# Layer 2's message loop: the experts' down products between the two batches of a lap, the up products at its end

## The chip, the core and the metric

The kernel runs on one core of one Trainium2 chip. TensorE does matrix products and transposes, VectorE (DVE in the rows) elementwise work, ScalarE (ACT) activations, GpSimd (POOL) starts the indirect DMAs that gather rows, and SyncE (SP) starts plain DMAs. Each engine runs its own list of instructions in order, and they meet through semaphores. The metric is the device time of one execution in microseconds (us); it was 18802.21 us before the change (median of three runs).

## The reference, cut to what matters

The model is a stack of four layers on 16384 tokens of 128 channels. The change touches only the second half of the third one (`L2_ffn`): attention over a graph of edges gives each token scores for four experts, and the experts are applied to every token.

```python
src = concatenate([edge_index[0], loops]); dst = concatenate([edge_index[1], loops])
e = leaky_relu(a_src[src] + a_dst[dst], negative_slope=0.2)
ee = exp(e - e_max[dst]); denom = segment_sum(ee, dst); alpha = ee / (denom[dst] + 1e-16)
agg = segment_sum(h[src] * alpha[:, :, None], dst).reshape(M, HEADS * NUM_EXPERTS) + b_gat
scores = _layernorm(agg, ln_gamma, ln_beta).reshape(M, HEADS, NUM_EXPERTS).mean(1)
...
for ei in range(NUM_EXPERTS):
    g = where(topk_i == ei, w, 0.0).sum(-1)
    hh = gelu(x @ W1[ei] + b1[ei])
    out = out + g[..., None] * (hh @ W2[ei] + b2[ei])
```

The experts' `hh @ W2 + b2` needs no scores, so the kernel computes it for all four experts while it goes through the edges, and only weighs and adds later.

## The kernel before

The kernel is a row of stages. In `layer2_ffn` the stage `gather_messages` (tag `l2m`) goes through the edges, sorted by destination, in batches of eight columns of 128 edges. One lap of its hardware loop (`turns_with_edges`) does two batches, which are called the first and the second batch here (k = 0 and k = 1). The steps are staggered: in the turn of batch n some engines work on n - 1 or n - 2.

For one batch the engines do this, in the order of their lists:

- VectorE: *sources* (L2406, which node each edge comes from, for GpSimd's gathers), *hot* (L2410, a matrix with a one where an edge meets its destination), *scores* (L2417 to L2424), *message* (L2429) and *summed* (L2443, eight small additions into `l2f_sums`, with an index loaded into a register for every second one).
- TensorE: *turned* (L2474, eight transposes of `hot`), *out* (L2492, eight products of `hot` and `message`, sixteen records in the trace), *at_destinations* (L2484, eight products of the turned `hot`, sixteen records; the index of every second one is loaded into a register ahead of it).
- ScalarE: *exp* (L2454, the exponential that `message` needs) and *hot_turned* (L2459, the copy of the transposes out of PSUM that `at_destinations` needs).
- GpSimd: eight gathers (L2388) a batch, after `sources` of that batch and `message` of the batch two before.

`turned` waits for `hot`; `out` waits for `message`; `message` waits for `exp`; `exp` waits for `shifted`, the last of the scores.

Beside this, `ExpertsAhead` (tag `l2x`) does the experts for one tile of 128 tokens in each lap, for 127 laps: *down* (L2288, eight products, sixteen records, the second layer for the present tile), then *up* (L2281, eight products, sixteen records, in two halves, the first layer for the next tile). ScalarE's *gelu* (L2298, eight activations) follows each half of `up` and writes what the next `down` reads. VectorE's *add_bias* (L2307) waits for `down`, adds a bias and writes the tile `l2x_done`, which SyncE stores. The second half of `up` waits for `add_bias` of the tile before it, since both use one PSUM bank. gelu and exp are in different tables of ScalarE, so each lap has two table loads of ScalarE (ACT_TABLE_LOAD).

The order in a lap is what `turns_with_edges` writes: a branch around both batches (`pair < needed`), and behind them a branch around the experts' part (`ahead`). TensorE's experts' part is `down` then `up`, ScalarE's is `gelu` of the next tile, VectorE's is `add_bias`; all three stand at the end of the lap.

The loop's count is fixed by the largest number of edges that could be padded in. Its laps are 3 to 265; laps 3 to 137 have batches, 3 to 129 have experts, and 128 laps at the end have neither: there each engine only takes its branches. After the loop TensorE does the last `down` and VectorE the last `add_bias`, and then the next stage begins.

Of the kernel before, what the change touches and what calls it, by code (L numbers as in the profile page):

```python
# [18 lines left out]
TILES = TOKENS // P  # L19
# [74 lines left out]
def over(ap, *shape):  # L94

    return ap.unsqueeze(len(ap.shape)).to_broadcast(list(shape))
# [2130 lines left out]
def turns_with_edges(engine, pairs, parts, ahead=None, first=None):  # L2227

    lags = max(lag for lag, _ in parts)
    first = first or (2 + lags + lags % 2 if lags else 2)  # L2230
    for turn in range(first):
        for lag, part in parts:
            if turn >= lag:
                part(turn - lag, (turn - lag) % 2)
    needed, most = pairs
    with engine.Fori(first // 2, most) as pair:
        with engine.If(pair < needed):
            for k in range(2):
                for lag, part in parts:
                    part(2 * pair + (k - lag), (k - lag) % 2)  # L2240
        if ahead:
            assert most >= first // 2 + TILES - 1
            with engine.If(pair < first // 2 + TILES - 1):
                ahead(engine.bass.s_assert_within(pair - first // 2, 0, TILES - 2, skip_runtime_bounds_check_because="the branch bounds it"))


class ExpertsAhead:
# [72 lines left out]
def gather_messages(nc, s, tag, block_of, table, at_dst, sums, heads, width, ahead):  # L2320
# [8 lines left out]
    FIRST_TURNS = 6  # L2329
    with ExitStack() as stack:  # L2330
# [17 lines left out]
        def gathering(engine):  # L2348

            return engine.value_load(block_of[0:1, WORDS:WORDS + 1], min_val=2, max_val=PAIRS - 1), PAIRS - 1  # L2350

        def computing(engine):

            return gathering(engine)[0] + 1, PAIRS
# [23 lines left out]
        with nc.Block() as block:  # L2378
# [14 lines left out]
            @block.vector  # L2393
            def _(v):
                v.wait_ge(ids, 1)
                v.tensor_copy(lanes, lane_id)

                for even, odd in ((block_of[0:1, 0:CUT], odd_a[:, 0:CUT]), (block_of[0:1, CUT:WORDS], odd_b[:, 0:WORDS - CUT])):
                    v.scalar_tensor_tensor(even, odd, float(NODE_BLOCKS), even, ALU.mult, ALU.add).then_inc(packed, 1)
                v.wait_ge(packed, 2)  # L2400

                def sources(n, k):

                    if not (isinstance(n, int) and n < 2):
                        v.wait_ge(gathered[k], 16 * BATCH * (n // 2))
                    read.did(v.tensor_copy(source[:, k, :], from_node[:, bass.ds(BATCH * n, BATCH)]), "source")  # L2406

                def marked(n, k):
                    pe_out.need(v, "out", n - 2)
                    marks.did(v.tensor_tensor(hot[:, k, :, :], lanes.unsqueeze(1).to_broadcast([P, BATCH, P]),  # L2410
                                              over(local[:, bass.ds(BATCH * n, BATCH)], P, BATCH, P), ALU.is_equal), "hot")

                def scores(n, k):
                    at = ps_dst[:, 0:2 * BATCH * heads].rearrange("p (j a h) -> p j a h", a=2, h=heads)
                    pe_hot.need(v, "dst", n)
                    v.wait_ge(gathered[k], 16 * BATCH * (n // 2) + 16 * BATCH)
                    weigh.did(v.tensor_tensor(score[:], taken[:, k, :, width:ROW], at[:, :, 0, :], ALU.add), "score")  # L2417
                    weigh.need(v, "score", n)
                    weigh.did(v.scalar_tensor_tensor(score[:], score[:], 0.2, score[:], ALU.mult, ALU.max), "leaky")
                    weigh.need(v, "leaky", n)  # L2420

                    weigh.did(v.tensor_tensor(least[:], score[:], at[:, :, 1, :], ALU.min), "least")
                    weigh.need(v, "least", n)
                    weigh.did(v.tensor_tensor(shifted[:, k, :, :], least[:], at[:, :, 1, :], ALU.subtract), "shifted")  # L2424

                def messages(n, k):
                    act_exp.need(v, "exp", n)
                    per_head = lambda ap: ap[:, k, :, 0:width].rearrange("p j (h e) -> p j h e", h=heads)
                    weigh.did(v.tensor_tensor(per_head(message), per_head(taken),  # L2429
                                              over(message[:, k, :, width:ROW], P, BATCH, heads, width // heads), ALU.mult), "message")  # L2430

                def summed(n, k):
                    pe_out.need(v, "out", n)
                    for j in range(BATCH):
                        if j % 2 == 0:
                            blocks = two_blocks(v, n, j)
                        b = blocks[j % 2]
                        if j > 0:
                            adds.need(v, f"sum{j - 1}", n)
                        else:  # L2440
                            adds.need(v, f"sum{BATCH - 1}", n - 1)
                        total = sums[:, bass.ds(b, 1), :].rearrange("p b r -> p (b r)")
                        adds.did(v.tensor_tensor(total, total, ps_out[k][:, j * ROW:(j + 1) * ROW], ALU.add), f"sum{j}")  # L2443

                add_bias = ahead.on_vector(v)
                turns_with_edges(v, computing(v), [(0, sources), (1, marked), (2, scores), (2, messages), (3, summed)], add_bias, FIRST_TURNS)
                add_bias(TILES - 1)

            @block.scalar
            def _(a):  # L2450
                def exp(n, k):
                    weigh.need(a, "shifted", n)
                    pe_out.need(a, "out", n - 2)
                    act_exp.did(a.activation(message[:, k, :, width:ROW], shifted[:, k, :, :], ACT.Exp), "exp")  # L2454

                def hot_turned(n, k):
                    pe_hot.need(a, "turned", n)
                    for h in range(2):
                        last = a.activation(hot_t[:, k, h * HALF:(h + 1) * HALF, :].rearrange("p j d -> p (j d)"), ps_turn[h][:], ACT.Copy)  # L2459
                    act_hot.did(last, "hot_t")  # L2460

                gelu = ahead.on_scalar(a)
                gelu(0)
                turns_with_edges(a, computing(a), [(2, exp), (1, hot_turned)], lambda tile: gelu(tile + 1), FIRST_TURNS)

            @block.tensor
            def _(p):
                p.wait_ge(packed, 2)

                def turned(n, k):  # L2470
                    marks.need(p, "hot", n)
                    act_hot.need(p, "hot_t", n - 1)
                    for j in range(BATCH):
                        last = p.transpose(ps_turn[j // HALF][:, (j % HALF) * P:(j % HALF + 1) * P], hot[:, k, j, :], s.ident[:])  # L2474
                    pe_hot.did(last, "turned")

                def at_destinations(n, k):
                    act_hot.need(p, "hot_t", n)
                    weigh.need(p, "shifted", n - 1)
                    for j in range(BATCH):  # L2480
                        if j % 2 == 0:
                            blocks = two_blocks(p, n, j)
                        b = blocks[j % 2]
                        last = p.matmul(ps_dst[:, 2 * heads * j:2 * heads * (j + 1)], hot_t[:, k, j, :],  # L2484
                                        at_dst[:, bass.ds(b, 1), :].rearrange("p b r -> p (b r)"), start=True, stop=True)
                    pe_hot.did(last, "dst")

                def out(n, k):
                    weigh.need(p, "message", n)
                    adds.need(p, f"sum{BATCH - 1}", n - 2)  # L2490
                    for j in range(BATCH):
                        last = p.matmul(ps_out[k][:, j * ROW:(j + 1) * ROW], hot[:, k, j, :], message[:, k, j, :], start=True, stop=True)  # L2492
                    pe_out.did(last, "out")

                down, up = ahead.on_tensor(p)

                def down_and_next_up(tile):
                    down(tile)
                    up(tile + 1, 1)
                    up(tile + 1, 0)  # L2500

                up(0, 1)
                up(0, 0)
                turns_with_edges(p, computing(p), [(1, turned), (2, out), (1, at_destinations)], down_and_next_up, FIRST_TURNS)
                down(TILES - 1)

            @block.sync
# [1013 lines left out]
```

## Time and profile before

| | us |
|---|---|
| median of three runs | 18802.21 (18795.13 to 18802.97) |
| the profiled execution, its own time | 18787.35 |
| its span in the trace | 18785.6 |
| the message loop: first `up` to last `down` | 6911 to 10362 |

The stages run one behind the other, so a change in this loop moves the end by what the loop itself gains or loses. The loop is read at three places: a lap in the middle, TensorE, VectorE and ScalarE apart; the granted clock of TensorE in parts of such a lap; and the end of the loop. The clock is given as a share of 2.4 GHz: 1.00 is 2.4 GHz, 0.50 is 1.2 GHz.

### The profile page before, as it was taken

Reading aid. Unit: us, or ns where it says so; the run is one execution under the profiler, and the core shown is the slowest. Engines: PE = TensorE matmul, PEld = TensorE weight load, DVE = VectorE, ACT = ScalarE, POOL = GpSimd, SP = SyncE. Lnnn points to the kernel's source line nnn. Section 1 sums busy time; section 2 is a strip of 40 time slices with the busy share of each in tenths; the row PEclk is TensorE's granted clock in tenths of the full one; section 3 lists DMA queues with packets and bytes.
Section 4 is the critical chain, followed back from the end, with each engine's and each line's share of the span. In section 5 each row is a group of like instructions: output and inputs, shape, how many; then the busy total and the mean of one; then the engine's idle time right before and its main releaser. Section 6 shows DMA issues by size and latency. Waiting matters only on the chain. (4 is left out here: it accounts for less than half of the span.)

```text
span 18785.6 us, 256110 instructions
## 1 busy us (share of the span) xinstructions
PE 13500.6 (72%) x67950; PEld 10480.0 (56%) x67951; DVE 11234.7 (60%) x25167; ACT 6883.3 (37%) x11444; POOL 8671.0 (46%) x9153
## 2 busy tenths in 40 slices
PE   0176258034478868888886288888888988888997
PEld 0164123012145558888886266666666666666765
DVE  8932223352477753333332667877878877788786
ACT  0010112032133222322322125555555555555554
POOL 0000220502200016666665047777777777777775
PEclk9555579556789866666665599999999999999998
DMA  0041211121100021111111365555555555555554
GB/s 27 0 65 23 64 50 50 36 50 37 44 10 12 11 18 17 17 17 17 18 17 11 109 141 80 81 81 80 82 81 81 80 81 81 81 81 81 82 81 81
DMA packets 1425402, 1013.26 MB, mean 54 GB/s; under 512 B 754994, under 2 KB 1269342, under 8 KB 1423068
## 3 DMA queue, kind: packets, MB, share of 16 engines
q0 software_dynamic: 291360, 475.56, 17.9%
q1 hardware_dynamic: 1132668, 519.83, 14.6%
q8 instruction: 359, 5.88, 0.2%
q10 hardware_dynamic: 576, 8.39, 0.1%
q14 instruction: 439, 3.60, 0.1%
HBM read 803.24 MB, written 200.31 MB: 53 GB/s over the span
## 5 line engine op out<-in xcount | busy, mean ns | idle before, releaser
L2935 PE MATMUL l3c_ps_set<-l3c_table,x_turned 128*128 (+1 forms) x24576 | 6254.6, 413 | 292.2 <-ACT x_turned L2902 219.2
L2935 PEld LDWEIGHTS l3c_ps_set<-l3c_table,x_turned 128*128 128x128 f32 x24576 | 4704.8, 194 | 1714.6 <-issue 342.2
L2968 POOL DMA_INDIRECT l3c_taps<-l3c_quads,l3c_entry_at x3456 | 3275.2, 948 | 1053.2 <-issue 1014.8
L2968 POOL DMA_INDIRECT x_turned<-l3c_quads,l3c_entry_at x2688 | 2541.1, 945 | 832.2 <-issue 791.1
L2388 POOL DMA_INDIRECT l2m_taken<-l2f_table,l2m_source x2192 | 2068.3, 944 | 1241.5 <-issue 662.5
L3058 DVE TENSOR_TENSOR x_turned<-l3c_ps_set,x_turned 128x288 f32<-128x288 f32 x3072 | 1385.2, 454 | 840.7 <-PE l3c_ps_set L2935 740.4
L2902 ACT ACTIVATE x_turned<-x_turned 128x1536 f32<-128x1536 f32 x1024 | 1521.2, 1486 | 32.5
L2899 ACT ACTIVATE x_turned<-x_turned,l3c_slab_row 128x384 f32<-128x384 f32 x2048 | 1087.9, 605 | 714.8 <-DMA x_turned<-l3c_heights 641.5
L2899 ACT ACTIVATE x_turned<-l3c_spread,l3c_slab_row 128x384 f32<-128x384 f32 x2048 | 1094.2, 605 | 600.3 <-PE l3c_ps_set L2935 507.6
L2443 DVE TENSOR_TENSOR l2f_sums<-l2f_sums,l2m_ps_out 128x20 f32 x2184 | 382.0, 175 | 1094.7 <-DVE l2f_sums L2443 895.6
L2484 PE MATMUL l2m_ps_dst<-l2f_at_dst,l2m_hot_t 128*128 x4400 | 987.2, 357 | 29.4 <-issue 19.0
L2484 PEld LDWEIGHTS l2m_ps_dst<-l2f_at_dst,l2m_hot_t 128*128 128x128 f32 x4400 | 962.5, 324 | 45.0 <-issue 42.8
L2492 PE MATMUL l2m_ps_out<-l2m_message,l2m_hot 128*128 128x20 f32 x4384 | 802.4, 336 | 234.8 <-DVE l2m_message L2429 234.8
L2492 PEld LDWEIGHTS l2m_ps_out<-l2m_message,l2m_hot 128*128 128x128 f32 x4384 | 800.1, 281 | 269.2 <-issue 269.1
L3087 DVE TENSOR_REDUCE x_turned<-l3c_taps 128x32 f32<-128x1152 f32 x384 | 818.4, 2131 | 7.4 <-DVE x_turned L3072 7.4
L2080 DVE TENSOR_TENSOR x_turned<-x_turned 128x2048 f32<-128x2048 f32 (+1 forms) x442 | 745.2, 1737 | 7.3 <-ACT x_turned L2102 1.6
L3064 DVE TENSOR_REDUCE x_turned<-x_turned 128x32 f32<-128x2592 f32 x256 | 730.7, 2854 | 8.8
L2298 ACT ACTIVATE l2x_hidden<-l2x_ps,l2x_b 128x128 f32<-128x128 f32 x1024 | 289.4, 371 | 1137.7 <-PE l2x_ps L2281 1121.5
L3080 DVE TENSOR_TENSOR l3c_taps<-l3c_taps,l3c_ps_corner 128x1152 f32<-128x1152 f32 x384 | 517.2, 1347 | 240.6 <-DMA l3c_taps<-l3c_quads,l3c_entry_at 240.3
L3087 DVE TENSOR_REDUCE x_turned<-x_turned 128x32 f32<-128x1152 f32 (+1 forms) x384 | 655.3, 1706 | 0.0
L2094 PE MATMUL edge_ps_turned<-ident,x_turned 128*128 128x128 f32 x416 | 78.2, 375 | 790.3 <-DVE x_turned L2080 790.3
L1014 POOL DMA_INDIRECT l0r_row<-l_results,l0r_at x256 | 258.2, 1008 | 835.6 <-DVE l0r_at L1032 762.3
(647 smaller groups left out, 20415.7 us busy)
## 6 DMA issues: line engine op xcount, KB each, us to landing
x_turned<-l3c_heights SPq DMA_DIRECT2D x512, 192.0 KB
l3c_spread<-l3c_heights SPq DMA_DIRECT2D x512, 192.0 KB
l3c_taps<-l3c_quads,l3c_entry_at POOLq DMA_INDIRECT x3456
l3c_quads<-l3p_corners SPq DMA_DIRECT2D x256, 192.0 KB, 3.5
x_turned<-l3c_quads,l3c_entry_at POOLq DMA_INDIRECT x2688
l2m_taken<-l2f_table,l2m_source POOLq DMA_INDIRECT x2192, 2.6
s_mix<-in_L_conv_weights SPq DMA_DIRECT2D x64, 512.0 KB, 9.9
l2f_store<-l2x_done SPq DMA_DIRECT2D x128, 256.0 KB, 2.5
```

Source lines behind the costliest of these rows:

```text
L2080: last = v.tensor_tensor(view(target)[:, half, :, :], low, high, pick)
L2388: q.indirect_dma_start(taken[:, k, j, :], None, table, bass.IndirectOffsetOnAxis(ap=source[:, k, j:j + 1], axis=0)).then_inc(gathered[k], 16)
L2484: last = p.matmul(ps_dst[:, 2 * heads * j:2 * heads * (j + 1)], hot_t[:, k, j, :], at_dst[:, bass.ds(b, 1), :].rearrange("p b r -> p (b r) ...
L2492: last = p.matmul(ps_out[k][:, j * ROW:(j + 1) * ROW], hot[:, k, j, :], message[:, k, j, :], start=True, stop=True)
L2899: last = a.activation(hats[:, m % 2, j, :], spread[m % 2], ACT.Abs, bias=slab_row[:, j:j + 1])
L2902: act_hat.did(a.activation(hats[:, m % 2, :, :], hats[:, m % 2, :, :], ACT.Relu, bias=1.0, scale=-1.0), f"hat{m}")
L2935: last = p.matmul(ps_set[number % BANKS][:, 0:WIDE], hats[:, m % 2, j, i * P:(i + 1) * P], values, start=(j == 0), stop=(j == SLABS - 1))
L2968: q.indirect_dma_start(taps[g][:, j - gathered[g].start, :], None, quads, bass.IndirectOffsetOnAxis(ap=entry_at[:, k, j:j + 1], axis=0)).t ...
L3058: mix.did(v.tensor_tensor(prods[:, number % K, :, :], values, across, ALU.mult), f"wide{number}")
L3064: mix.did(v.tensor_reduce(sampled[:, k % 2, g * CV:(g + 1) * CV], prods.rearrange("p n c x -> p c n x"), AX_XY, ALU.add), f"dense{g}")
L3080: mix.did(v.tensor_tensor(pixels, pixels, over(weights, P, 4 * count, CV), ALU.mult), f"weighted{g}")
L3087: mix.did(v.tensor_reduce(sampled[:, k % 2, (DENSE + g) * CV:(DENSE + g + 1) * CV], pixels.rearrange("p q c -> p c q"), AX, ALU.add), f"su ...
```

## The change

`turns_with_edges` takes for `ahead` a pair, one part behind each batch, and puts a branch around each batch and around each part. TensorE's `down` now stands behind the first batch, `up` behind the second. VectorE's `add_bias` stands behind the first batch. ScalarE's `gelu` stays at the end of the lap. All other steps are the same, and so is their work. GpSimd's loop uses the same function, so it has a second branch in each lap too.

```diff
     with engine.Fori(first // 2, most) as pair:
-        with engine.If(pair < needed):
-            for k in range(2):
+        for k in range(2):
+            with engine.If(pair < needed):
                 for lag, part in parts:
                     part(2 * pair + (k - lag), (k - lag) % 2)
-        if ahead:
-            assert most >= first // 2 + TILES - 1
-            with engine.If(pair < first // 2 + TILES - 1):
-                ahead(engine.bass.s_assert_within(pair - first // 2, 0, TILES - 2, skip_runtime_bounds_check_because="the branch bounds it"))
+            if ahead and ahead[k]:
+                assert most >= first // 2 + TILES - 1
+                with engine.If(pair < first // 2 + TILES - 1):
+                    ahead[k](engine.bass.s_assert_within(pair - first // 2, 0, TILES - 2, skip_runtime_bounds_check_because="the branch bounds it"))
...
-                turns_with_edges(v, computing(v), [(0, sources), (1, marked), (2, scores), (2, messages), (3, summed)], add_bias, FIRST_TURNS)
+                turns_with_edges(v, computing(v), [(0, sources), (1, marked), (2, scores), (2, messages), (3, summed)], (add_bias, None), FIRST_TURNS)
...
-                turns_with_edges(a, computing(a), [(2, exp), (1, hot_turned)], lambda tile: gelu(tile + 1), FIRST_TURNS)
+                turns_with_edges(a, computing(a), [(2, exp), (1, hot_turned)], (None, lambda tile: gelu(tile + 1)), FIRST_TURNS)
...
-                def down_and_next_up(tile):
-                    down(tile)
+                def next_up(tile):
                     up(tile + 1, 1)
                     up(tile + 1, 0)
...
-                turns_with_edges(p, computing(p), [(1, turned), (2, out), (1, at_destinations)], down_and_next_up, FIRST_TURNS)
+                turns_with_edges(p, computing(p), [(1, turned), (2, out), (1, at_destinations)], (down, next_up), FIRST_TURNS)
```

TensorE, between the last product of the first batch's `at_destinations` (L2484) and the transposes of the second batch (L2474):

```order
 L2484 ISA
 L2484 MATMUL l2m_ps_dst<-l2f_at_dst,l2m_hot_t 128x8
-L42 REGISTER_ALU
+L2238 UNCONDITIONAL_BRANCH
+L2243 COMPARE_AND_BRANCH
+L42 ISA
+L2288 MATMUL l2x_ps<-l2x_w,l2x_hidden 128x128 x8
+L2243 UNCONDITIONAL_BRANCH
+L2238 COMPARE_AND_BRANCH
+L42 ISA
 L2474 MATMUL l2m_ps_turn<-ident,l2m_hot 128x128 x8
```

The eight products of `down` came in, with two branches on either side of them.

TensorE, at the end of the lap, between `at_destinations` of the second batch and `up` (L2281):

```order
 L2484 ISA
 L2484 MATMUL l2m_ps_dst<-l2f_at_dst,l2m_hot_t 128x8
-L2237 UNCONDITIONAL_BRANCH
+L2238 UNCONDITIONAL_BRANCH
 L2243 COMPARE_AND_BRANCH
-L42 ISA
-L2288 MATMUL l2x_ps<-l2x_w,l2x_hidden 128x128 x8
 L2281 ISA
 L2281 MATMUL l2x_ps<-x_turned,l2x_w 128x128 x8
```

`down` left, and `up` follows the second batch at once.

VectorE, between the last addition of the first batch's `summed` (L2443) and `sources` of the second batch (L2406):

```order
 L2443 TENSOR_TENSOR l2f_sums<-l2f_sums,l2m_ps_out 128x20
+L2238 UNCONDITIONAL_BRANCH
+L2243 COMPARE_AND_BRANCH
+L42 ISA
+L2306 ISA
+L2307 TENSOR_TENSOR l2x_done<-l2x_ps,l2x_b 128x512
+L2243 UNCONDITIONAL_BRANCH
+L2238 COMPARE_AND_BRANCH
 L2405 ISA
 L2406 ISA
 L2406 COPY l2m_source<-l2m_from_node 128x8
```

`add_bias` (L2307) with its waits for `down` (L42, the helper for semaphores) and for the last tile's store (L2306) now stands ahead of the second batch's `sources` and `hot`; before, it stood ahead of the first batch's, at the lap's end.

## Rows read from the trace of the kernel before

**Rows 1.** Stretches of the loop: laps, empty end; busy us, PEclk, DMA share, GB/s

```profile
core 0: us, PE busy (x) PEld busy (x) DVE busy (x) ACT busy (x) POOL busy (x), PEclk, DMA share, GB/s
7000.00:10080.00 3080.00, 2663.68 (x14105) 2575.83 (x14105) 1028.13 (x3903) 925.30 (x2016) 1900.76 (x2015) 0.64 0.16 17
10230.00:10356.00 126.00, 0.00 (x0) 0.00 (x0) 0.00 (x0) 0.00 (x0) 0.00 (x0) 0.50 0.00 0
```

**Rows 2.** Line 2307 in the loop: count, ns min/median/max, first and last start

```profile
L2307 DVE TENSOR_TENSOR l2x_done<-l2x_ps,l2x_b x127: 690/692/693, 6988.2 to 10070.1; 128x512 f32<-128x512 f32 x127
```

**Rows 3.** Timeline, TensorE, one lap: start us, us, what, [idle before <-releaser]

```profile
8529.58 2.28 PE L2281 MATMUL l2x_ps<-x_turned,l2x_w 128*128 x16
8532.35 1.09 PE L2474 MATMUL l2m_ps_turn<-ident,l2m_hot 128*128 128x128 f32 x8 [0.49 <-DVE l2m_hot L2410]
8535.07 2.48 PE L2492 MATMUL l2m_ps_out<-l2m_message,l2m_hot 128*128 128x20 f32 x16 [1.63 <-DVE l2m_message L2429]
...
8541.92 1.97 PE L2474 MATMUL l2m_ps_turn<-ident,l2m_hot 128*128 128x128 f32 x8 [0.93 <-DVE l2m_hot L2410]
8543.68 3.44 PE L2492 MATMUL l2m_ps_out<-l2m_message,l2m_hot 128*128 128x20 f32 x16
8546.96 3.56 PE L2484 MATMUL l2m_ps_dst<-l2f_at_dst,l2m_hot_t 128*128 x16
8550.37 3.47 PE L2288 MATMUL l2x_ps<-l2x_w,l2x_hidden 128*128 128x128 f32 x16
8553.67 2.28 PE L2281 MATMUL l2x_ps<-x_turned,l2x_w 128*128 x16
```

**Rows 4.** Timeline, ScalarE, the end of that lap: gelu, and exp behind it

```profile
8554.77 2.37 ACT L2298 ACTIVATE l2x_hidden<-l2x_ps,l2x_b 128x128 f32<-128x128 f32 x8 [8.45 <-PE l2x_ps L2281]
8557.17 1.28 ACT L2454 ACT_TABLE_LOAD   x1
```

**Rows 5.** Timeline, TensorE, a lap some 75 us later

```profile
8608.40 1.96 PE L2492 MATMUL l2m_ps_out<-l2m_message,l2m_hot 128*128 128x20 f32 x16 [2.32 <-DVE l2m_message L2429]
...
8612.20 2.13 PE L2484 MATMUL l2m_ps_dst<-l2f_at_dst,l2m_hot_t 128*128 x8 [0.33 <-issue]
...
8623.71 3.76 PE L2288 MATMUL l2x_ps<-l2x_w,l2x_hidden 128*128 128x128 f32 x16
...
8630.08 1.09 PE L2474 MATMUL l2m_ps_turn<-ident,l2m_hot 128*128 128x128 f32 x8 [0.28 <-DVE l2m_hot L2410]
```

**Rows 6.** Timeline, VectorE, the same place: add_bias, sources, hot

```profile
8627.62 0.69 DVE L2307 TENSOR_TENSOR l2x_done<-l2x_ps,l2x_b 128x512 f32<-128x512 f32 x1 [5.71 <-PE l2x_ps L2288]
8628.49 0.17 DVE L2406 CAST l2m_source<-l2m_from_node 128x8 int32 x1 [0.17 <-issue]
8628.72 1.23 DVE L2410 TENSOR_TENSOR l2m_hot<-l2m_ps_lanes,l2m_local 128x1024 f32<-128x1024 f32 x1
```

**Rows 7.** Timeline, all engines, the stage's start: the first `up` and its gelu

```profile
6911.20 3.75 PE L2281 MATMUL l2x_ps<-x_turned,l2x_w 128*128 128x128 f32 x16 [57.79 <-DVE l2f_block_of L2399]
...
6913.28 1.14 ACT L2298 ACTIVATE l2x_hidden<-l2x_ps,l2x_b 128x128 f32<-128x128 f32 x4 [3.86 <-PE l2x_ps L2281]
...
6914.99 1.15 ACT L2298 ACTIVATE l2x_hidden<-l2x_ps,l2x_b 128x128 f32<-128x128 f32 x4 [0.56 <-PE l2x_ps L2281]
```

**Rows 8.** Stretches with the granted clock: behind the first up, and within a lap

```profile
6915.10:6918.40 3.30, 1.23 (x12) 1.00 (x10) 0.00 (x0) 3.28 (x7) 2.54 (x3) 1.00 0.16 10
8529.40:8536.40 7.00, 4.79 (x39) 4.21 (x37) 3.45 (x10) 4.77 (x12) 2.06 (x3) 0.99 0.17 41
8536.40:8553.40 17.00, 16.07 (x76) 15.97 (x76) 4.74 (x21) 2.60 (x4) 12.73 (x15) 0.50 0.14 8
```

**Rows 9.** Timeline, TensorE, the loop's end: the last `down`

```profile
10358.73 3.56 PE L2288 MATMUL l2x_ps<-l2x_w,l2x_hidden 128*128 128x128 f32 x15 [128.82 <-issue]
```

**Rows 10.** TensorE's sequencer in the empty laps, by line: count, ns min/median/max

```profile
L2236 PEldq COMPARE_BRANCH  x129: 76/208/208, 10229.2 to 10358.6; - x129
L2243 PEldq COMPARE_BRANCH  x129: 212/212/236, 10228.8 to 10358.2; - x129
```

**Rows 11.** Waits of GpSimd in the laps: us in total, times, longest

```profile
POOL l2m_taken L2388 <- DVE l2m_message L2429: 569.2, 126, 5.6
```

## The prediction

> **What bounds the kernel now.** I looked first at what the loop is limited by. TensorE is busy for 2664 of 3080 us of the laps [rows 1], GpSimd, the next, for 1901, and GpSimd still waits some 4.5 us a lap for `message` (569.2 us, 126 times) [rows 11]. So TensorE and those it waits for set the lap. The starts of `add_bias` give its length: (10070.1 - 6988.2) / 126 = 24.46 us over 127 laps [rows 2].
>
> Then one lap on TensorE, from `up` to the next `up`, 24.09 us [rows 3]. Reading the starts as a chain: `up` to the first batch's `out` 5.49; from there to the second batch's `turned` 6.85; `turned` to `out` 1.76; `out` to `at_destinations` 3.28; on to `down` 3.41; `down` to `up` 3.30. The reader is to see three waits in it: 0.49 us for the first batch's `hot`, 1.63 us for its `message`, 0.93 us for the second batch's `hot`. Behind the 1.63 stands ScalarE: gelu runs 2.37 us from `up`'s first half on, and the table load for exp can only start behind it [rows 4].
>
> The third view is the clock. In this lap TensorE had 2.4 GHz (0.99) for 7 us, from `up` to the first batch's `out`, and 1.2 GHz (0.50) for the 17 us after that, although it was busy for 16.07 of them [rows 8]. The same sixteen records of `up` or `out` take about 2 us at the high clock and 3.4 us at the low one [rows 3, 5]. The high clock comes behind `down`; before it TensorE did the second batch's `out` and `at_destinations`, busy all the time, and the clock did not rise.
>
> **What the change takes away.** VectorE no longer has `add_bias` ahead of the first batch's `hot`, so the 0.49 us wait goes. It is worth nothing: `out` comes next, and it waits for `message`, which hangs on `up`, gelu, table load and exp, all still in that order at the lap's end. What is late next is the same `message`. `up`'s second half no longer waits for an `add_bias` just before it; gelu's eight activations are back to back already [rows 4], so this too is nothing. `down` and `up` themselves cost the same work.
>
> **What it adds on VectorE and TensorE.** `add_bias` waits for `down`, and behind it on VectorE's list now stand the second batch's `sources` and `hot`, for which TensorE's second `turned` waits. Today that round trip is there as well, but `up` runs under it. In [rows 5, 6] it is 8623.71 to 8630.08, 6.4 us from the start of `down` to the next `turned`: 3.9 until `add_bias`, 0.9 to `sources`, 1.6 through `hot`. After the change nothing fills the 2.6 us behind `down`. VectorE comes early to its wait: its `summed` ends before the second `hot`, today 0.93 us after TensorE is free, and now `down` lies between.
>
> So a lap after the change is the chain `up`, `out` 1, `down`, `turned` 2, `up`:
>
> - A, `up` to `out` 1: 5.5 us with `up` at the high clock [rows 3]. With `up` at the low clock the stage's start shows its chain: gelu ends 6914.99 + 1.15 - 6911.20 = 4.94 us after `up` began [rows 7], against 8554.77 + 2.37 - 8553.67 = 3.47 [rows 3, 4]; so 5.5 + 1.5 = 7.0.
> - B, `out` 1 to `down`: 3.28 + 3.41 = 6.7 at the low clock [rows 3]. With the high clock 8608.40 to 8612.20 + 2.13, 5.9: there the register loads hold `at_destinations` up (the 0.33 us of "issue") [rows 5].
> - C, `down` to `turned` 2: 6.4, as above.
> - D, `turned` 2 to `up`: 1.76 + 3.28 + 3.41 = 8.45, low clock [rows 3].
>
> **The clock.** Today `down` raises it and `up` right behind profits. Apart, `up` follows `at_destinations`, so it starts low, and `down` is followed by an idle 2.6 us. A single block of sixteen can raise the clock: behind the stage's first `up`, alone, it was 1.00 for the next 3.3 us [rows 8]. I take it that `up` raises it, at its end, and that `out` 1 and `at_destinations` 1 run with it; what `down` raises falls into the wait. That lap is 7.0 + 5.9 + 6.4 + 8.45 = 27.75 us. Low throughout, it is 7.0 + 6.7 + 6.4 + 8.45 = 28.55. With the rise already early in `up` it is 5.5 + 5.9 + 6.4 + 8.45 = 26.25. These are the bounds.
>
> The Trainium skill, "TensorE: Matmul & The Clock Gate", section "HAM oscillation — how this bites in real kernels", speaks against this change: waits between bursts of products bring the engine back to half rate. The trace agrees that the low clock returns after the waits of every lap [rows 8]; by the rule at its strictest the lap would be the 28.55.
>
> Against 24.46, 27.75 is 3.29 us a lap, and over 127 laps +418 us (bounds +227 and +519).
>
> **What it adds in the empty laps.** 128 laps at the loop's end only branch, and TensorE's last `down` stands behind them: it was idle 128.82 us [rows 9], 1.006 us a lap, for three conditional branches and two register operations. The change makes it five branches. One lasts 208 to 212 ns [rows 10], and a third of the lap is 335 ns; with the gap and some of the register work I take 275: 2 x 0.275 x 128 = +70 us, bounds 2 x 0.21 x 128 = 54 and 2 x 0.335 x 128 = 86. VectorE gets one branch more, and waits for TensorE here anyway.
>
> The Trainium skill, "Advanced Engine Details and Errata", section "Control Flow Timing", puts a compare-and-branch at about 108 ns. TensorE's rows have twice that. By the page the two would cost 28 us, an estimate, in place of 70.
>
> **Costed at nothing.** GpSimd's extra branch, under its 4.5 us of waiting a lap; ScalarE's, under its wait for `up` (8.45 us) [rows 4]; the store on SyncE, issued earlier in the lap and needed a lap later; TensorE's own branches in laps with work, since its sequencer runs ahead at the low clock (no idle between `at_destinations` and `down` today, with branches there too [rows 3]). Without that last cover they would cost another 0.55 x 127 = 70 us.
>
> **The sum.** 418 + 70 = +488 us on the profiled execution's 18787.35, so 19275. The median of the runs is 14.9 us above that execution; on the median it is 18802 + 488 = **19290 us**. With the bounds: 18802 + 227 + 54 = 19083 and 18802 + 519 + 86 = 19407.
>
> **Rivals.** *The clock comes up early or twice a lap.* If `down` also raises it for long enough to reach the second batch's `out`, D falls to 1.76 + 5.9 = 7.7, and with A at 5.5 the lap is 5.5 + 5.9 + 6.4 + 7.7 = 25.5; with the rise in `up` alone 26.25. In time 18802 + 132 + 70 = 19004 to 19099. For it: each block alone can raise the clock. Against it: in both places TensorE waits right behind the block.
>
> *The high clock stays, and the loop gets faster.* With `down` and `up` spread over the lap the low level might never return. Then A is 5.5, B about 3.8 + 0.98 + 0.4 = 5.2 (the last half of `at_destinations` at the speed of [rows 5]'s `out`, plus one load wait), C 6.4 - 3.76 + 1.96 = 4.6, D 1.76 + 5.2 = 7.0: 22.3 us, 2.16 less a lap, -274 + 70 = -204, so 18598. The point from which it decides: below 24.46 - 70 / 127 = 23.9 us a lap it gains, below 23.6 by more than 0.2%. Against it: today 17 us of nearly unbroken work stay low [rows 8].
>
> *Nothing fills, and the gaps add.* If TensorE's branches also show in the laps and the clock stays low, 519 + 86 + 70 give 19477.
>
> **How the numbers follow.** The forecast (a lap of 27 to 28.55 us, low clock for most of it) has 0.73; the early or double rise 0.15; the high clock 0.07, of which 0.04 end faster and 0.03 near no change; the gaps that add 0.05. The range 19060 to 19420 holds the forecast and the slower part of the first rival, about 0.8. Faster by over 0.2% (about what a measurement of this kernel can tell from no change): 0.04; within: 0.03; slower: 0.93.
>
> **What would show it.** Right: `turned` of the second batch waits some 2.5 us for `hot` in each of 127 laps (about 320 us in all), the first batch's `turned` waits for none; `out` 1 still waits for `message`; `add_bias` starts are 27 to 28.5 us apart; the granted clock over the laps is below 0.64; the idle time ahead of the last `down` is near 199 us. Wrong: laps under 26 us with a mean clock above 0.64, or a last idle time near 129 us, or a second `turned` that waits less than 1 us.

## The result

The changed kernel takes 19377.49 us (median of four runs, 19366.59 to 19382.45) where the kernel before, beside it, takes 18802.59: 1.0304 of its time, with a 95% interval of 1.0286 to 1.0322. That is 575 us more, where the prediction had 488. The profiled execution took 19382.45 us, with a span of 19380.7; the rows below are from it, and the program's names and lines are those of before.

The starts of `add_bias` give the lap (count, ns min/median/max, first and last start; answers to [rows 2]):

```profile
L2307 DVE TENSOR_TENSOR l2x_done<-l2x_ps,l2x_b x127: 691/692/693, 6987.4 to 10564.6; 128x512 f32<-128x512 f32 x127
```

(10564.6 - 6987.4) / 126 = 28.39 us a lap, against 24.46: 3.93 us more, 495 over the 126 laps between them. The whole stage, from its first `up` to the last `down`, begins here (answers to [rows 7]) and ends at 10940.20 (shown below):

```profile
6919.30 3.75 PE L2281 MATMUL l2x_ps<-x_turned,l2x_w 128*128 128x128 f32 x16 [61.01 <-DVE l2f_block_of L2399]
```

That is 4020.9 us against 3447.5 (6911.20 to 10358.73), 573 more. The two spans differ by 595 us; the other 22 lie ahead of the loop (8) and behind it (14), in stages that the change doesn't touch.

The laps as stretches (busy us of each engine, granted clock, DMA share, GB/s; answers to [rows 1]):

```profile
7000.00:10560.00 3560.00, 2891.64 (x14050) 2770.39 (x14050) 1001.40 (x3886) 1072.21 (x2137) 1893.11 (x2008) 0.59 0.14 15
```

The work is the same, and TensorE is busy for 228 us more, since its mean granted clock fell from 0.64 to 0.59. ScalarE is busy for 147 us more, which was not expected.

One lap and a bit on TensorE (start us, us, what, [idle before <-releaser]; answers to [rows 3, 5]):

```profile
8531.36 3.34 PE L2281 MATMUL l2x_ps<-x_turned,l2x_w 128*128 x16
8534.53 1.04 PE L2474 MATMUL l2m_ps_turn<-ident,l2m_hot 128*128 128x128 f32 x8
8537.89 1.96 PE L2492 MATMUL l2m_ps_out<-l2m_message,l2m_hot 128*128 128x20 f32 x16 [2.32 <-DVE l2m_message L2429]
...
8543.65 3.76 PE L2288 MATMUL l2x_ps<-l2x_w,l2x_hidden 128*128 128x128 f32 x16
8549.50 1.09 PE L2474 MATMUL l2m_ps_turn<-ident,l2m_hot 128*128 128x128 f32 x8 [2.10 <-DVE l2m_hot L2410]
8552.30 3.60 PE L2492 MATMUL l2m_ps_out<-l2m_message,l2m_hot 128*128 128x20 f32 x16 [1.71 <-DVE l2m_message L2429]
8555.73 3.56 PE L2484 MATMUL l2m_ps_dst<-l2f_at_dst,l2m_hot_t 128*128 x16
8559.15 3.76 PE L2281 MATMUL l2x_ps<-x_turned,l2x_w 128*128 x16
```

Three things are to be seen. The first batch's `turned` waits for nothing now, and its `out` still waits for `message`. The second batch's `turned` waits 2.10 us for `hot`. Its `out`, which waited for nothing before, waits 1.71 us for `message`. In sum (engine, line, waited for: us, times, longest):

```profile
PE l2m_ps_out L2492 <- DVE l2m_message L2429: 391.6, 254, 2.3
PE l2m_ps_turn L2474 <- DVE l2m_hot L2410: 265.9, 127, 2.1
```

Before, over the laps, `out` waited 226.4 us in 126 places: once a lap, now twice. ScalarE shows what the second wait is (answers to [rows 4]):

```profile
8550.31 1.28 ACT L2454 ACT_TABLE_LOAD   x1 [11.92 <-DVE l2m_shifted L2424]
8551.60 0.23 ACT L2454 ACTIVATE l2m_message<-l2m_shifted 128x32 f32<-128x32 f32 x1
```

A table load stands ahead of the second batch's exp, where the kernel before has none, although the first batch's exp used the same table half a lap earlier. ScalarE had been idle for 11.92 us, but the load stands behind the wait for `shifted`, so all of it lies on the path to `message`. Over the loop, grouped by line (count | busy us, mean ns | idle before), after and then before:

```profile
L2454 ACT ACT_TABLE_LOAD x271 | 347.7, 1283 | 1669.0 <-DVE l2m_shifted L2424 1666.7
```

```profile
L2454 ACT ACT_TABLE_LOAD x136 | 174.5, 1283 | 65.4 <-DVE l2m_shifted L2424 61.9
```

That is 135 loads more, one for each lap with batches. The order of ScalarE's instructions shows where it comes from: with the new branch around the second batch, the program has a load behind the branch, and behind the wait (L42).

```
 L2459 ACTIVATE l2m_hot_t<-l2m_ps_turn 128x512 x2
-L42 ISA
+L2238 UNCONDITIONAL_BRANCH
+L2238 COMPARE_AND_BRANCH
+L42 ISA
+L42 REGISTER_ALU
+L2454 ACT_TABLE_LOAD
 L2454 ACTIVATE l2m_message<-l2m_shifted 128x8x4
```

The Trainium skill, "ScalarE activation tables: per-element evaluation and per-set limits", section "Table sets in the compiler and the runtime", says that the back end places the table loads per block. The order and the 271 loads agree: the second batch, behind a branch of its own, loads the table again.

VectorE at `down`'s end (answers to [rows 6]), and the granted clock of four stretches of the lap above (columns as in the stretches above; answers to [rows 8]):

```profile
8547.56 0.69 DVE L2307 TENSOR_TENSOR l2x_done<-l2x_ps,l2x_b 128x512 f32<-128x512 f32 x1 [4.32 <-PE l2x_ps L2288]
8548.16 0.16 DVE L2406 CAST l2m_source<-l2m_from_node 128x8 int32 x1
8548.23 1.22 DVE L2410 TENSOR_TENSOR l2m_hot<-l2m_ps_lanes,l2m_local 128x1024 f32<-128x1024 f32 x1
```

```profile
8534.40:8541.10 6.70, 4.09 (x35) 3.78 (x33) 0.99 (x5) 3.82 (x9) 2.49 (x4) 0.99 0.09 4
8541.10:8547.40 6.30, 5.83 (x25) 5.36 (x25) 0.70 (x4) 0.00 (x0) 4.78 (x6) 0.50 0.16 8
8547.40:8551.00 3.60, 1.10 (x9) 0.86 (x8) 2.56 (x7) 0.69 (x1) 0.81 (x1) 0.95 0.28 79
8551.00:8562.00 11.00, 9.70 (x45) 9.71 (x46) 3.75 (x15) 3.84 (x8) 6.83 (x8) 0.51 0.11 6
```

TensorE has 2.4 GHz twice in this lap: behind `up`, and behind `down`. The second time it works for 1.10 of 3.60 us, then waits for the second `message`, and the second `out` runs at 1.2 GHz. Not every lap has both: the second `turned` takes 1.1 to 1.3 us, about as here, in 65 of 126 laps, and 1.97, as at 1.2 GHz, in the other 61. At the loop's end (answers to [rows 9]):

```profile
10940.20 3.77 PE L2288 MATMUL l2x_ps<-l2x_w,l2x_hidden 128*128 128x128 f32 x16 [197.23 <-issue]
```

The empty laps cost 197.23 us instead of 128.82, 68.4 more. Of the 573 us another 7 lie in the eight laps with batches and without experts (166.8 us from the last `up` to the end of the last `at_destinations`, against 160.1), and 3 ahead of the first lap's `up`.

### The profile page after: what moved, and what is told of

It reads as the page before. It is cut to its first block and busy times, and to the rows that moved or that the text cites. A ratio compares the mean times of both kernels' runs of the same rounds, so it can differ in the third digit from the quotient of the medians.

```text
span 19380.7 us, 257696 instructions
## 1 busy us (share of the span) xinstructions
PE 13783.6 (71%) x67950; PEld 10714.6 (55%) x67951; DVE 11213.3 (58%) x25167; ACT 7040.8 (36%) x11579; POOL 8674.7 (45%) x9153
## 5 line engine op out<-in xcount | busy, mean ns | idle before, releaser
L2492 PE MATMUL l2m_ps_out<-l2m_message,l2m_hot 128*128 128x20 f32 x4384 | 852.7, 348 | 405.6 <-DVE l2m_message L2429 405.6
L2443 DVE TENSOR_TENSOR l2f_sums<-l2f_sums,l2m_ps_out 128x20 f32 x2184 | 382.5, 175 | 1100.2 <-DVE l2f_sums L2443 896.7
L2484 PE MATMUL l2m_ps_dst<-l2f_at_dst,l2m_hot_t 128*128 x4400 | 989.9, 358 | 21.2 <-issue 10.8
L2484 PEld LDWEIGHTS l2m_ps_dst<-l2f_at_dst,l2m_hot_t 128*128 128x128 f32 x4400 | 967.7, 327 | 34.5 <-issue 32.2
L2474 PE MATMUL l2m_ps_turn<-ident,l2m_hot 128*128 128x128 f32 x2200 | 433.8, 363 | 283.3 <-DVE l2m_hot L2410 283.3
```

## The experiments

Ratios are to the kernel before, run beside each.

| run | median us | ratio, 95% | lap us | clock over laps | idle ahead of last `down` |
|---|---|---|---|---|---|
| before | 18802.59 | 1 | 24.46 | 0.64 | 128.8 |
| after | 19377.49 | 1.0304 (1.0286 to 1.0322) | 28.39 | 0.59 | 197.2 |
| e1 | 19221.84 | 1.0229 (1.0212 to 1.0246) | 27.31 | 0.63 | 198.2 |
| e2 | 19047.78 | 1.0134 (1.0118 to 1.0151) | 26.17 | 0.63 | 162.8 |
| e3 | 19152.84 | 1.0191 (1.0174 to 1.0208) | 27.31 | 0.63 | 129 |
| e4 | 18715.74 | 0.9958 (0.9942 to 0.9975) | 23.89 | 0.69 | 129 |
| e5 | 19033.23 | 1.0130 (1.0113 to 1.0147) | 26.36 | 0.68 | 129 |
| e6 | 18715.42 | 0.9961 (0.9947 to 0.9975) | 23.91 | 0.72 | 129 |
| e7 | 19144.49 | 1.0190 (1.0173 to 1.0207) | 27.27 | 0.63 | 129 |
| e8 | 18532.80 | 0.9854 (0.9837 to 0.9870) | 22.34 | 0.72 | 129 |
| e9 | 18626.95 | 0.9903 (0.9886 to 0.9919) | 23.04 | 0.65 | 129 |

Laps are from the starts of `add_bias`, the clock from one stretch over the laps. In their rows the line numbers are up to 11 higher, so they are best read by the names.

**e1: one branch on ScalarE and GpSimd.** The changed kernel, but an engine with no part behind the first batch has both batches in one branch, as before.

```diff
-        for k in range(2):
+        if not (ahead and ahead[0]):
             with engine.If(pair < needed):
-                for lag, part in parts:
-                    part(2 * pair + (k - lag), (k - lag) % 2)
+                for k in range(2):
+                    for lag, part in parts:
+                        part(2 * pair + (k - lag), (k - lag) % 2)
+        for k in range(2):
+            if ahead and ahead[0]:
+                with engine.If(pair < needed):
...
```

> The kernel after, but ScalarE (and GpSimd) keep one branch around both batches. Theory L: the second branch made ScalarE load the exp table again for the second batch (271 loads of L2454 in place of 136), on the way to message and out: some 1.04 us in each of 127 laps plus some 1.1 us in each of the 8 laps without experts, 141 us. So 19377 - 141 = 19236, 136 loads, and the second batch's out waits for message by well under 1 us. Rival C: the granted clock sets the lap and takes a shorter wait back: 19330 to 19380, with the loads gone all the same.

Measured: 0.0075 less of the time before, some 141 us; the lap lost 28.39 - 27.31 = 1.08 us, 137 over the laps. The 135 loads are gone:

```profile
L2460 ACT ACT_TABLE_LOAD x136 | 174.5, 1283 | 61.5 <-DVE l2m_shifted L2430 59.3
```

and the second `out` of a lap waits 0.29 us for `message` in place of 1.71. GpSimd's branch went in the same run, but in the kernel after GpSimd itself waits 1106.5 us for `message`, in 253 places, so it had time to spare. The table load is the cause. The clock took a part of it back: as means over the laps, the second `turned` to `up` fell from 9.64 to 8.28 us, but the first `out` to `down` rose from 6.04 to 6.84, since the first `out` takes over 3.2 us, as at 1.2 GHz, in every lap of e1 and in 14 of 126 of the kernel after.

**e2: the branches alone.** The kernel before with four branches in a lap, and all parts where they were.

```diff
-        with engine.If(pair < needed):
-            for k in range(2):
+        for k in range(2):
+            with engine.If(pair < needed):
                 for lag, part in parts:
                     part(2 * pair + (k - lag), (k - lag) % 2)
...
-                turns_with_edges(a, computing(a), [(2, exp), (1, hot_turned)], lambda tile: gelu(tile + 1), FIRST_TURNS)
+                turns_with_edges(a, computing(a), [(2, exp), (1, hot_turned)], (None, lambda tile: gelu(tile + 1)), FIRST_TURNS)
...
```

> The branches of the kernel after, with down, up and add_bias all at the end of the lap as before. Nothing is moved. Theory L: the extra table load costs 141 us here too, and TensorE's one extra branch 0.27 us in each of 128 empty laps, 34 us: 18802 + 175 = 18977. Rival M: all that the change costs comes from the move, and the loads lie beside other work: 18802 + 34 = 18836.

Measured: 254 us more than before, where 175 were expected. The tail has +34 us, for one more branch of TensorE in 128 empty laps: 0.27 us each. The lap has +1.71:

```profile
8543.30 1.97 PE L2474 MATMUL l2m_ps_turn<-ident,l2m_hot 128*128 128x128 f32 x8 [1.15 <-DVE l2m_hot L2410]
8546.10 3.60 PE L2492 MATMUL l2m_ps_out<-l2m_message,l2m_hot 128*128 128x20 f32 x16 [0.83 <-DVE l2m_message L2429]
```

From the second `turned` to `out` it is 2.80 us, as in the kernel after, in place of 1.76 [rows 3]: 1.04 for the table load, without any move. Another 0.22 is a longer wait for `hot`. Most of the remaining 0.45 is TensorE's own work at a lower mean clock: it is busy for 2691 of 3270 us, 21.54 us a lap, against 21.15 before [rows 1]. So without the move the branches cost some 220 us in the laps with batches, more than the 141 of the load with the move.

**e3: the move alone.** The new order, written inside one branch around both batches: no second table load, and the empty laps as before.

```diff
...
+        with engine.If(pair < needed):
+            for k in range(2):
+                for lag, part in parts:
+                    part(2 * pair + (k - lag), (k - lag) % 2)
+                if k == 0:
+                    ahead_of(0)
+        ahead_of(1)
```

`ahead_of(k)` is the experts' branch with `ahead[k]` in it, if there is such a part.

> down and add_bias between the two batches as in the kernel after, but their branch lies inside one branch around both batches, so the empty laps have three branches as before and ScalarE has no second table load. Theory L: what is left is the move: 19377 - 141 - 68 = 19168 (the round trip behind down and the lower clock, 2.9 us a lap), idle time ahead of the last down 129 us. Rival M: 19377 - 68 = 19309.

Measured: 1.0191, 359 us more than before, and a lap of 27.31 us. e1 has the same lap, so the other 69 us of e1 are its empty laps: 2 branches x 128 x 0.27. And since TensorE has one branch more in the live laps of e1 than in those of e3, that one costs nothing there. One lap of e3 on TensorE:

```profile
8544.00 3.39 PE L2286 MATMUL l2x_ps<-x_turned,l2x_w 128*128 x16
8547.23 1.04 PE L2479 MATMUL l2m_ps_turn<-ident,l2m_hot 128*128 128x128 f32 x8
8550.59 3.60 PE L2497 MATMUL l2m_ps_out<-l2m_message,l2m_hot 128*128 128x20 f32 x16 [2.32 <-DVE l2m_message L2434]
8554.02 3.56 PE L2489 MATMUL l2m_ps_dst<-l2f_at_dst,l2m_hot_t 128*128 x16
8557.43 3.50 PE L2293 MATMUL l2x_ps<-l2x_w,l2x_hidden 128*128 128x128 f32 x16
8563.03 1.15 PE L2479 MATMUL l2m_ps_turn<-ident,l2m_hot 128*128 128x128 f32 x8 [2.10 <-DVE l2m_hot L2415]
8564.47 3.60 PE L2497 MATMUL l2m_ps_out<-l2m_message,l2m_hot 128*128 128x20 f32 x16 [0.29 <-DVE l2m_message L2434]
8567.90 3.56 PE L2489 MATMUL l2m_ps_dst<-l2f_at_dst,l2m_hot_t 128*128 x16
8571.31 3.39 PE L2286 MATMUL l2x_ps<-x_turned,l2x_w 128*128 x16
```

Both stretches at 2.4 GHz (0.98 and 0.99 in 8547.10 to 8550.40 and 8560.80 to 8564.00) hold a `turned` (1.04 and 1.15 us) and a wait, and little else; every `out` and `at_destinations` takes 3.4 to 3.6 us. From the kernel after by e1 and e3 to the kernel before, the steps are 141 us for the second table load, 71 for the branches in the empty laps and 359 for the move (by the ratios, 0.0075 + 0.0038 + 0.0191). They add up to the whole by construction, and e2 shows that the price of the branches depends on the order around them.

**e4: the round trip taken away.** As e3, but `add_bias` stands behind the second batch's `message` on VectorE, so that `sources` and `hot` don't wait for `down`.

```diff
             for k in range(2):
-                for lag, part in parts:
+                for at, (lag, part) in enumerate(parts):
+                    if k == 1 and at == behind:
+                        ahead_of(0)
                     part(2 * pair + (k - lag), (k - lag) % 2)
-                if k == 0:
-                    ahead_of(0)
...
-                turns_with_edges(v, ... (3, summed)], (add_bias, None), FIRST_TURNS)
+                turns_with_edges(v, ... (3, summed)], (add_bias, None), FIRST_TURNS, behind=4)
```

> As the run with the move only, but on VectorE add_bias stands behind the second batch's message, not ahead of its sources and hot. Theory R (the round trip down, add_bias, hot, turned is what the move costs): the second turned no longer waits, the lap is 7.0 + 5.9 to 6.7 + 3.4 + 8.45 = 24.75 to 25.55 us, so 18802 + 37 to 138 = 18840 to 18940. Rival C (the lower clock is what it costs, and it stays): more than 25.8 us a lap, 18970 or more.

Measured: 18716, faster than expected and 0.4% faster than before. One step on one engine's list takes 437 us off e3. On TensorE:

```profile
8547.75 3.76 PE L2293 MATMUL l2x_ps<-l2x_w,l2x_hidden 128*128 128x128 f32 x16
8551.31 1.32 PE L2479 MATMUL l2m_ps_turn<-ident,l2m_hot 128*128 128x128 f32 x8
8552.46 1.86 PE L2497 MATMUL l2m_ps_out<-l2m_message,l2m_hot 128*128 128x20 f32 x16
```

`turned` follows 3.56 us after `down` began, in place of 5.60, and the clock that `down` raised now holds `out` too, which takes 1.86 us and not 3.60. So the round trip cost more than its own 2.1 us, by the clock that it left unused.

**e5: the wait filled with work.** As e3, with four products behind `down` (`FILL` is 4) that nobody reads; they go where the next `turned` writes.

```diff
             self.pe.did(last, "down")
+            for n in range(FILL):
+                p.matmul(self.spare[:, P * n:P * (n + 1)], self.hidden[:, 0, n % 2, :], self.w2[:, 0, n % 2, :], start=True, stop=True)
...
```

> The run with the move only, with four more products (eight records) behind down, whose result nobody reads: they lie in the 2.1 us in which the second turned waits for hot. Theory C (the high clock that down raises is spent in that wait): with the wait filled the high clock reaches the second batch's out, which then takes 2 in place of 3.4 us, and part of what follows; the lap falls from 27.31 us to 25.3 to 26.3, so 18900 to 19030 although more work is done. Rival W (only the waits count, and their length is fixed by VectorE): the lap stays at 27.3 and the time at 19150, or rises where the four products outlast the wait.

Measured: more work, and 0.0061 less time than e3, some 115 us; at 19033, with 26.36 us a lap, it lies just past the slow end of what was expected (19030, 26.3). Rows of e5, from `down` on:

```profile
8555.53 3.42 PE L2296 MATMUL l2x_ps<-l2x_w,l2x_hidden 128*128 128x128 f32 x16
8558.79 1.06 PE L2299 MATMUL l2m_ps_turn<-l2x_w,l2x_hidden 128*128 128x128 f32 x8
8561.05 1.10 PE L2485 MATMUL l2m_ps_turn<-ident,l2m_hot 128*128 128x128 f32 x8 [1.21 <-DVE l2m_hot L2421]
8562.50 1.96 PE L2503 MATMUL l2m_ps_out<-l2m_message,l2m_hot 128*128 128x20 f32 x16 [0.35 <-DVE l2m_message L2440]
```

`hot` comes as late as in e3 (5.52 us after `down` began), but the second `out` takes 1.96 us in place of 3.60, and under 3.2 in all 126 laps. So part of what the move cost was the clock lost in the wait, apart from the wait itself. The Trainium skill, "TensorE: Matmul & The Clock Gate", section "HAM oscillation — how this bites in real kernels", says that waits between bursts bring the engine back to half rate. Here the trace agrees: 0.63 over the laps with the wait, 0.68 with it half filled, 0.69 with it gone (e4). But work without a wait did not by itself bring the high clock back: in e3 TensorE was busy for 10.00 of the 10.00 us from 8550.60 to 8560.60, all at 0.50.

**e6 and e7: exp ahead of gelu.** To take the first batch's wait for `message` away, gelu moves behind the first batch's exp, ahead of its `hot_turned`: in e6 in the order of e4, in e7 in the order of before. The gelu of a tile then stands in the lap of its own `down`, so `gelu(0)` ahead of the loop goes.

```diff
-                gelu(0)
-                turns_with_edges(a, computing(a), [(2, exp), (1, hot_turned)], (None, lambda tile: gelu(tile + 1)), FIRST_TURNS)
+                turns_with_edges(a, computing(a), [(2, exp), (1, hot_turned)], (gelu, None), FIRST_TURNS, behind=(0, 1), tiles=TILES)
```

> As the run with add_bias behind the second batch's message, and on ScalarE gelu now stands behind the first batch's exp, so message and out no longer hang on up, gelu and a table load. Theory G (the 2.3 us that the first out waits for message are on the path that sets the lap): up to out takes 3.4 + 1.6 = 5.0 us at the low clock in place of 6.9, so the lap falls by 1.5 to 2 us and the time to 18716 - 190 to 250 = 18465 to 18525. Rival D (TensorE's register loads in at_destinations, and VectorE's summed, bound the lap from the other side): less than 0.8 us a lap, 18615 or more.

> The kernel before with the same change on ScalarE alone: gelu behind the first batch's exp; down, up and add_bias stay at the end of the lap. Theory G: the first out waits for message no longer, but the first turned still waits 0.5 us for hot behind add_bias, so up to out falls from 5.5 to 7 us by 1.2 to 2: 18794 - 150 to 250 = 18545 to 18645. It tells what the place of down and up is worth by itself: if this run ends at or under the one with everything, the move brings nothing once its waits are gone. Rival D: less than 0.8 us a lap, 18690 or more.

Measured: e6 gains nothing on e4, and e7 loses 354 us on before, where both were expected to gain. The wait had only moved. ScalarE and TensorE in e7:

```profile
8536.36 0.23 ACT L2461 ACTIVATE l2m_message<-l2m_shifted 128x32 f32<-128x32 f32 x1 [12.81 <-DVE l2m_shifted L2431]
8536.61 1.28 ACT L2305 ACT_TABLE_LOAD   x1
8537.90 2.18 ACT L2305 ACTIVATE l2x_hidden<-l2x_ps,l2x_b 128x128 f32<-128x128 f32 x8
8540.10 1.28 ACT L2466 ACT_TABLE_LOAD   x1
8541.39 1.08 ACT L2466 ACTIVATE l2m_hot_t<-l2m_ps_turn 128x512 f32<-128x512 f32 x2
```

```profile
8543.52 4.38 PE L2490 MATMUL l2m_ps_dst<-l2f_at_dst,l2m_hot_t 128*128 x16 [4.50 <-issue]
```

`hot_turned` stands behind two table loads and gelu now, and `at_destinations` waits 4.50 us. The profile calls this wait "issue"; ScalarE's row, which ends at 8541.39 + 1.08 = 8542.47, tells what all but the last 1.05 us of it was. Those go to the load of the first index, which begins on TensorE's sequencer only then (8542.7). In e6 the same place waits some 1.5 us (1.53 and 1.47 in two laps).

**e8 and e9: gelu one step later.** The same two kernels with gelu behind the first batch's `hot_turned`.

```diff
-                turns_with_edges(a, computing(a), [(2, exp), (1, hot_turned)], (gelu, None), FIRST_TURNS, behind=(0, 1), tiles=TILES)
+                turns_with_edges(a, computing(a), [(2, exp), (1, hot_turned)], (gelu, None), FIRST_TURNS, behind=(0, 2), tiles=TILES)
```

> The kernel of e6 (down between the batches, add_bias behind the second batch's message), with gelu moved one step further back on ScalarE: behind the first batch's hot_turned instead of ahead of it. Theory (the wait moved from message to hot_turned): in e6 at_destinations of the first batch waited 1.5 us a lap for hot_turned, which stood behind gelu and two table loads; that wait goes. New on the path is gelu for down: table load 1.28 and gelu 2.18 run beside at_destinations, 2.2 us at the high clock and 3.5 at the low one, so down waits 0 to 1.3 us. The lap is 23.91 less 0.2 to 1.5, 22.4 to 23.7 us, and the time 18525 to 18690. Rival (with these waits gone the loop is held by register loads of TensorE's small products and by GpSimd, busy some 15 us a lap, and the gain of any one wait is given back at the next): 18690 to 18740, as e4 and e6.

> The kernel before (up and down at the lap's end, add_bias where it was), with gelu alone moved on ScalarE: behind the first batch's hot_turned instead of at the lap's end ahead of exp. Theory (e7 lost 354 us because hot_turned stood behind gelu and two table loads, 4.5 us of waiting at at_destinations): with gelu behind hot_turned that wait goes, and so does the 1.63 us wait of the first out for message, since exp no longer stands behind gelu; the second batch's exp stands behind table load, gelu and table load, 4.7 us after hot_turned, where TensorE needs 5.4 to its second out. The lap is 24.46 less up to 1.63, 22.8 to 24.0 us, and the time 18590 to 18740. Rival (the clock pays: the wait taken away shifts TensorE's blocks against its high stretches, as in e7 whose lap held at 27.3): a lap of 24.4 or more, 18790 or more.

Measured: both times as their first theory had them, 0.9854 and 0.9903, each faster than before (by 1.5% and 1.0%) and after. A lap of e8 is 22.34 us, of e9 23.04. What TensorE still waits for in e8's laps:

```profile
PE l2m_ps_dst L2490 <- issue: 375.2, 784, 0.6
PE l2m_ps_turn L2480 <- DVE l2m_hot L2417: 16.4, 12, 3.6
```

No wait for `message` is left. The table load for exp is off the path too: it runs directly behind gelu, ahead of the wait for `shifted`, and ScalarE was idle for 2.4 us in all ahead of the 135 loads.

```profile
L2461 ACT ACT_TABLE_LOAD x135 | 173.2, 1283 | 2.4
```

So `down` between the batches is worth having, 0.0049 of the time or some 92 us (e8 against e9, with `add_bias` behind the second `message` in e8), once `add_bias` and gelu stand where nobody waits behind them.

## Why the prediction was right and wrong

**What was right.** The direction, and its mechanism: a round trip through VectorE stands open behind `down`, and where `down` raises the clock (65 of 126 laps, every lap of e3), the high clock falls into it. e4 and e5 show the two halves apart. The second `turned` waits in each of 127 laps (265.9 us, forecast about 320), the first waits for none, the clock is 0.59 (forecast below 0.64), and the last idle time is 197.23 us (forecast 199). The two branches at 0.275 us were 70 us in the sum, and e1 against e3 measures 69. TensorE's and GpSimd's branches in the laps were rightly costed at nothing: TensorE has no idle time between `at_destinations` and `down` in any lap, and GpSimd waits longer than before.

**The step that failed.** ScalarE's extra branch, costed at nothing "under its wait for `up`". The branch's own time is hidden there. But the branch brought a table load with it, and that stands behind the wait for `shifted`, on the path, where no idle time of ScalarE hides it. With it term D, from the second `turned` to `up`, is 9.65 us (8549.50 to 8559.15; 9.64 as a mean) and not 8.45. It costs 141 us, more than the whole miss of 87.

**The terms that were mis-sized.** As means over 125 laps, A is 6.91 us (forecast 7.0), B 6.04 (5.9), C 5.81 (6.4) and D 9.64 (8.45), together 28.4 against 27.75. So C, the round trip, was put too high. The 6.4 came from a lap in which 0.87 us pass from `add_bias` to `sources` and 0.23 on to `hot` [rows 6]; in the lap above it is 0.60 and 0.07. The move alone had been put at 27.75 us a lap and is 27.31 in e3, but not by the forecast's clock: in e3 the first `out` and `at_destinations` run at 1.2 GHz in every lap, with A 6.58, B 6.84, C 5.60 and D 8.28. For such a lap the prediction had 28.55. So the move was over-costed by 59 us (418 against 359), and it came that close by luck: the clock that it counted on in B failed to come, and A, C and D were each too high. This gave back a part of what the table load took. That the total ended 87 us from the forecast is in part luck too.

**The rivals.** That the clock comes up twice a lap did happen, in the lap above and in every lap of e3. It did not give what that rival had counted on, since the second time is spent on `turned` and a wait; the prediction's reason against it, that TensorE waits right behind the block, is what the rows show. That the high clock stays came true in part, and only in kernels with fewer waits (e4, e5, e6 and e8, 0.68 to 0.72), not in this change. The prediction's 18598 for it lies between e4 and e8, but none of these is the kernel that it was for.

**A page against the row.** For the branches the Trainium skill, "Advanced Engine Details and Errata", section "Control Flow Timing", puts a compare-and-branch at about 108 ns, from which 28 us had been estimated. The trace disagrees: 69 were measured, and the row's 212 ns a branch, which makes 54, came closer.

## What to carry to other kernels

Before a block of work is put between two others, follow what each engine has queued behind it: here one `add_bias` ahead of `hot` cost 437 us, and the same order with `add_bias` later beat the kernel before. A new branch on ScalarE is to be read in the order of instructions for ACT_TABLE_LOAD, since a load behind a semaphore wait isn't hidden by idle time (the second load of the kernel after), and one ahead of the wait is (e8). And a wait removed is worth something only if the instruction moved out of the way does not land ahead of another that TensorE waits for (e7 against e9: the same edit one step apart, 354 us lost and 180 gained).

## What was not expected of the hardware

At 2.4 GHz `at_destinations` is held up by its register loads, so that the high clock gives it nothing. The products, the register operations and the loads of the index (TENSOR_LOAD) of one `at_destinations`, in e8 (granted clock 1.00 from 8548.2 to 8554.0) and then products and register operations in e3 at 0.50 (count, ns min/median/max, first and last start):

```profile
L2490 PE MATMUL l2m_ps_dst<-l2f_at_dst,l2m_hot_t x16: 256/256/362, 8550.6 to 8554.5; 128*128 x16
L2490 PEldq FUSED_REGOPS  x8: 84/86/98, 8550.4 to 8554.0; - x8
L2365 PEldq TENSOR_LOAD <-l2f_block_of x4: 298/305/332, 8549.8 to 8553.1; - x4
```

```profile
L2489 PE MATMUL l2m_ps_dst<-l2f_at_dst,l2m_hot_t x16: 361/361/361, 8554.0 to 8557.2; 128*128 x16
L2489 PEldq FUSED_REGOPS  x8: 84/86/102, 8552.0 to 8555.5; - x8
```

At 1.2 GHz the sequencer is 2 us ahead of the products and the block takes 3.2 us from first to last start. At 2.4 GHz it is 0.2 us ahead, each pair of products waits for its index, and the block takes 3.9. One index for two products (four records) takes the sequencer (8553.1 - 8549.8) / 3 = 1.1 us, of which the load is 0.3; the products need 0.61 us at 2.4 GHz and 0.85 at 1.2. With `out`, which falls from 3.43 to 2.35 us (start to the next start), the two are 6.84 us at the low clock (8564.47 to 8571.31 in e3) and 6.48 at the high one (8548.24 to 8554.72 in e8). The 0.48 to 0.52 us of "issue" between groups of four records in e8, 375.2 us over its laps, is this. Whether an earlier load of the indices would give it back was not tried.
